# Row-half operand stacks and zero products in a first attention, and its output projection placed in the last norm

**Profile.** How to read it: one execution, slowest core, us unless ns; L and a number is a source line. 1 busy time by engine, 2 the same in 40 slices (tenths; PEclk the granted TensorE clock), 3 DMA queues, 4 the chain that set the end, 5 groups by cost and what they waited for, 6 DMA issues and landing times.

```text
span 831.9 us, 30514 instructions; the slowest of 8 cores (819.6 to 831.9 us)
## 1 busy us (share of the span) xinstructions
PE 731.2 (88%) x10528; PEld 457.1 (55%) x10528; DVE 583.0 (70%) x975; ACT 567.1 (68%) x1149; POOL 371.2 (45%) x333
## 2 busy tenths in 40 slices
PE   4779898888998998989989999899989987899974
PEld 3424333345565665756656666666656665566652
DVE  4657667507987887778878877668777785567732
ACT  3304565787788787887878868688687785568723
POOL 9503123253575544555436445364453544334430
PEclk9657999999999999999999999899999998799986
DMA  3237100017565464655546546365454754335410
GB/s 101 67 65 193 56 2 2 13 30 219 173 189 153 135 186 136 189 155 132 173 130 189 156 124 171 104 188 158 130 154 113 211 138 124 93 83 168 132 34 14
DMA packets 90653, 103.64 MB, mean 125 GB/s; under 512 B 10884, under 2 KB 80516, under 8 KB 90244
## 3 DMA queue, kind: packets, MB, share of 16 engines
q1 hardware_dynamic: 90504, 101.69, 43.9%
HBM read 24.06 MB, written 1.55 MB: 31 GB/s over the span
## 4 chain that ended last, share of the span: by engine, by line
PE 68%; issue 7%; DVE 7%; ACT 6%; DMA 5%; POOL 4%; SPq 3%; DVEq 0%; ACTq 0%; POOLq 0%
PE pqk L1265 10%; PE pattn L1344 7%; PE pscore L1316 7%; PE py L1355 7%; PE pqk L1295 6%; PE a_pacc L529 4%; DMA rinv<-rinvc 4%; PE pattn L1329 3%; PE a_pG L474 3%; PE a_pS L494 3%; PE pqk L1363 2%; PE px L1363 2%; PE px L1400 2%; DVE a_halfmax L379 2%; PE px L1379 2%
## 5 line engine op out<-in xcount | busy, mean ns | idle before, releaser
L886 POOL TENSOR_TENSOR prob<-prob,rec 128x320 f32<-128x320 f32 (+2 forms) x96 | 103.2, 1074 | 296.5 <-DVE rec L1003 296.5
L882 POOL TENSOR_TENSOR rot<-rot,swp 128x640 f32<-128x640 f32 (+5 forms) x96 | 145.8, 1519 | 17.6 <-DVE swp L967 17.6
L967 DVE TENSOR_TENSOR rot<-raw,table 128x640 f32<-128x640 f32 (+5 forms) x96 | 104.4, 1087 | 26.1 <-ACT raw L1141 26.1
L442 ACT ACTIVATE a_work<-a_pS 128x544 f32<-128x544 f32 x118 | 67.6, 624 | 66.7 <-PE a_pS L494 66.6
L978 DVE SCALAR_TENSOR_TENSOR qkn<-rinv,rot 128x640 f32<-128x640 f32 (+5 forms) x96 | 86.3, 899 | 31.2 <-DMA rinv<-rinvc 28.5
L1149 ACT ACTIVATE lnss<-pqk,epsc 128x320 f32<-128x320 f32 (+5 forms) x96 | 50.1, 522 | 82.1 <-PE pqk L1295 81.3
L985 DVE TENSOR_REDUCE negm<-pscore 128x5 f32<-128x320 f32 (+2 forms) x96 | 46.0, 479 | 66.6 <-PE pscore L1316 65.8
L1265 PE MATMUL pqk<-x_high,wqk_high 128*128 128x320 f32 (+5 forms) x192 | 78.7, 410 | 14.7 <-DVE x_low L919 11.8
L379 DVE TENSOR_REDUCE a_halfmax<-a_pG 128x1 f32<-128x512 f32 x102 | 68.3, 690 | 27.1 <-PE a_pG L474 26.5
L967 DVE TENSOR_TENSOR swp<-swp,table 128x640 f32<-128x640 f32 (+5 forms) x96 | 79.0, 823 | 8.0 <-DMA swp<-raw 7.5
L1355 PE MATMUL py<-ot,wo 128*128 128x320 f32 (+4 forms) x192 | 78.6, 493 | 1.6 <-ACT ot L1175 1.6
(11 more groups left out here) (159 smaller groups left out, 1607.4 us busy)
## 6 DMA issues: line engine op xcount, KB each, us to landing
swp<-raw SPq DMA_DIRECT2D x112, 160.0 KB, 2.3
rinv<-rinvc SPq DMA_DIRECT2D x112, 160.0 KB, 2.9
vb<-va SPq DMA_DIRECT2D x52, 192.0 KB, 2.9
raw_w<-in_w_qk SPq DMA_DIRECT2D x48, 128.0 KB, 2.5
vb<-va SPq DMA_DIRECT2D x32, 128.0 KB, 2.4
raw_w<-in_w_v SPq DMA_DIRECT2D x24, 128.0 KB, 2.4
wo<-in_w_oB SPq DMA_DIRECT2D x24, 128.0 KB, 2.9
swp<-raw SPq DMA_DIRECT2D x16, 192.0 KB, 2.9
```

What stands on the lines that cost most here:

```text
L442: nc.scalar.activation(prob[:, n % NPROB, :].rearrange("p (c n) -> p c n", c=C), chunks(score_tile(n)), ACT.Exp, scale=SCALE_A).then_inc(e ...
L882: nc.gpsimd.tensor_tensor(rot[:, u % 2, :, 0:n], rot[:, u % 2, :, 0:n], swp[:, u % 2, :, 0:n], ALU.add).then_inc(rotated, 1)
L886: nc.gpsimd.tensor_tensor(prob_view(u), prob_view(u), by_column(rec, u), ALU.mult).then_inc(prob_ready, 1)
L967: nc.vector.tensor_tensor(dst[:, u % 2, :, 0:n], src[:, u % 2, :, 0:n], table[:, which:4:2, lo:hi], ALU.mult).then_inc(done, 1)
```

**Timings so far.**

- median of 3 runs: 836.71 us (836.2 to 897.61)
- profiled execution, its own time: 833.43 us
- its span (slowest core): 831.9 us; the 8 cores 819.6 to 831.9
- PE, busy share of the span: 88%
- VectorE (DVE) / ScalarE (ACT) / GpSimd (POOL): 70% / 68% / 45%
- mean granted TensorE clock, that core: 0.943

**Computes.**

```python
xn = layernorm(x)                              # x: 4 x 1024 x 128
out = x + first_attention(xn) + layers(xn)

def first_attention(xn):                       # 16 heads of 8 dimensions
    q, k, v = rope(xn @ w_q.T), rope(xn @ w_k.T), xn @ w_v.T
    coefs = softmax(q @ k.T / sqrt(8))         # over all keys
    coefs = where(causal, coefs, 0)            # masked after the softmax
    return (coefs @ v) @ w_o.T

def layers(xn):                                # 6 times: local attention (16 heads of 64), then a gated network
    for i in range(6):
        xn = local_attention(shift(xn), window=32) + xn
        xn = gated_ffn(layernorm(shift(xn))) + xn
    return xn
```

**Modification.** It does five things.

- The stacks of the heads with odd place in their group go to rows 64 to 127, the others to rows 0 to 63, with the maximum in row 48 of each half. Products of the scores use 64 rows, those of the maxima 48.
- The scores of two heads are issued alternately, chunk by chunk, and the maxima of a pair of heads as well.
- Each stack transfer becomes two, one for each row half (in groups 0 and 1 the second half is issued by ScalarE's queue); the maxima of a group take 6 transfers where it was 5.
- Products of a zero tile of 128 rows by 512 columns are added: two ahead of every second tile of the first maxima, six and four around the first transposition, twelve ahead of the first scores, and eight products at the last norm's variance, with the mask as operand.
- The output projection of the first attention is cut in products of one group and half, spread over slots `NU + 2` to `NU + 4`; VectorE's addition of it moves from slot `NU + 2` to `NU + 5`.

```diff
 TERMS_K = [0, 1, 0, 1, 2, 0]
-SHIFT_ROW = 96
+SHIFT_ROW = len(TERMS_Q) * 8
+HALF_ROWS = 64
 EPS = 1e-5
...
+def stack_place(g, i):
+    return i % 2 * HALF_ROWS, i // 2 * NG + g
...
         epsc = sb("a_eps", [P, 1])
+        idle_in = sb("a_idle_in", [P, BANK], BF16)
...
         cos_part, sin_part, rest = (work[:, n * 2 * S:(n + 1) * 2 * S].rearrange("p (k n) -> p k n", k=2) for n in range(3))
-        qs = sb("a_qstack", [P, HA * W], BF16)
-        ks = sb("a_kstack", [P, HA * S], BF16)
+        qs = sb("a_qstack", [P, HA // 2 * W], BF16)
+        ks = sb("a_kstack", [P, HA // 2 * S], BF16)
         halfmax = sb("a_halfmax", [P, MAXIMA, KC])
...
         acc_taken = sem("a_acc_taken")
-        NDMA_STACK = 16 * 2 * len(TERMS_Q)
-        NDMA_SHIFT = 16 * (GROUP + 1)
+        NDMA_STACK = 16 * 2 * 2 * len(TERMS_Q)
+        NDMA_SHIFT = 16 * (GROUP + 2)
...
+        MAX_ORDER = [(FULL * i + block) * KC + c for pair in range(0, GROUP, 2) for block in range(FULL)
+                     for c in range(KC) for i in (pair, pair + 1)] + [(MAXIMA - 1) * KC + c for c in range(KC)]
...
                 for kt in range(KT):
-                    steps += [("max", g + 1, i) for i in range(guard_before(kt), guard_before(kt + 1))]
+                    steps += [("max", g + 1, i) for i in MAX_ORDER[guard_before(kt):guard_before(kt + 1)]]
                     if kt == KT - 2:
...
+        def part_to_stacks(queue, part, g, b):
+            queue.wait_ge(parts_out[part], 32)
+            for stack, side, terms, n in ((qs, 0, TERMS_Q, W), (ks, 1, TERMS_K, S)):
+                for t in range(len(terms)):
+                    if terms[t] == part:
+                        at = b * HALF_ROWS + DA * t
+                        rows = stack[at:at + DA, :].rearrange("r (j g n) -> r g j n", g=NG, n=n)
+                        src = part_scr[side, part, :, 0:n].rearrange("(j b g r) n -> r b g j n", b=2, g=NG, r=DA)
+                        queue.dma_start(rows[:, g], src[:, b, g]).then_inc(stacks_in[g], 16)
...
-            def part_to_stacks(part, which, heads):
-                sp.wait_ge(parts_out[part], 32)
-                for stack, side, terms, n in ((qs, 0, TERMS_Q, W), (ks, 1, TERMS_K, S)):
-                    for t in range(len(terms)):
-                        if terms[t] == part:
-                            rows = stack[DA * t:DA * t + DA, :].rearrange("r (h n) -> r h n", h=HA)
-                            src = part_scr[side, part, :, 0:n].rearrange("(h r) n -> r h n", r=DA)
-                            sp.dma_start(rows[:, heads, :], src[:, heads, :]).then_inc(stacks_in[which], 16)
-            group_heads = lambda g: slice(g, HA, NG)
-            part_to_dram(0)
-            part_to_stacks(0, 0, group_heads(0))
-            part_to_dram(1)
-            part_to_stacks(1, 0, group_heads(0))
-            part_to_dram(2)
-            part_to_stacks(2, 0, group_heads(0))
             for part in range(3):
-                part_to_stacks(part, 1, group_heads(1))
-            shift = qs[SHIFT_ROW:SHIFT_ROW + 1, :].rearrange("a (i g n) -> a g i n", g=NG, n=W)
+                part_to_dram(part)
+                part_to_stacks(sp, part, 0, 0)
+            for part in range(3):
+                part_to_stacks(sp, part, 1, 0)
+            shift = [qs[at:at + 1, :].rearrange("a (j g n) -> a g j n", g=NG, n=W) for at in (SHIFT_ROW, HALF_ROWS + SHIFT_ROW)]
+            own = negmt[GROUP * FULL:MAXIMA, :].rearrange("a (j b n) -> a b j n", b=2, n=OWN)
             for g in range(NG):
...
                 for i in range(GROUP):
-                    sp.dma_start(shift[:, g, i, 0:FULL * P], negmt[FULL * i:FULL * (i + 1), :]).then_inc(m_in, 16)
-                sp.dma_start(shift[:, g, :, FULL * P:W], negmt[GROUP * FULL:MAXIMA, :]).then_inc(m_in, 16)
+                    sp.dma_start(shift[i % 2][:, g, i // 2, 0:FULL * P], negmt[FULL * i:FULL * (i + 1), :]).then_inc(m_in, 16)
+                for b in range(2):
+                    sp.dma_start(shift[b][:, g, :, FULL * P:W], own[:, b]).then_inc(m_in, 16)
                 if g == 0:
...
                         for part in range(3):
-                            part_to_stacks(part, later, group_heads(later))
+                            for b in range(2):
+                                part_to_stacks(sp, part, later, b)
                     load_next()
...
             nc.gpsimd.memset(epsc[:, :], EPS).then_inc(eps_set, 1)
+            nc.gpsimd.memset(idle_in[:, :], 0.0).then_inc(idle_set, 1)
             nc.gpsimd.memset(qs[:, :], 0.0).then_inc(zeroed, 1)
...
+            for g in range(2):
+                for part in range(3):
+                    part_to_stacks(act, part, g, 1)
...
                     for hd in range(GROUP) if t == MAXIMA - 1 else (t // FULL,):
-                        h = head(g, hd)
+                        at, h = stack_place(g, hd)
                         rows, q0 = (slice(hd * OWN, (hd + 1) * OWN), FULL * P) if t == MAXIMA - 1 else (slice(0, P), t % FULL * P)
-                        last = nc.tensor.matmul(gbank(n)[rows, :], qs[0:SHIFT_ROW, h * W + q0:h * W + q0 + rows.stop - rows.start],
-                                                ks[0:SHIFT_ROW, h * S + c * BANK:h * S + (c + 1) * BANK], start=True, stop=True,
+                        last = nc.tensor.matmul(gbank(n)[rows, :], qs[at:at + SHIFT_ROW, h * W + q0:h * W + q0 + rows.stop - rows.start],
+                                                ks[at:at + SHIFT_ROW, h * S + c * BANK:h * S + (c + 1) * BANK], start=True, stop=True,
                                                 skip_group_check=True)
...
-            def score(g, kt, hd):
-                n = (g * KT + kt) * GROUP + hd
-                if kt == 0 and hd == 0:
+            def score(g, kt, pair):
+                if kt == 0 and pair == 0:
                     pe.wait_ge(m_in, NDMA_SHIFT * (g + 1))
-                in_last = n - LAST_GROUP
-                if in_last < 2 and n >= 2:
-                    pe.wait_ge(exped, n - 1)
-                elif in_last > 2:
-                    pe.wait_ge(exped, n - 2)
-                h = head(g, hd)
-                dst = score_tile(n)
                 for c in range(C):
-                    last = nc.tensor.matmul(dst[:, c * BANK:c * BANK + CHA], ks[:, h * S + kt * P:h * S + (kt + 1) * P],
-                                            qs[:, h * W + c * CHA:h * W + (c + 1) * CHA], start=True, stop=True)
-                last.then_inc(scored, 1)
+                    for hd in (pair, pair + 1):
+                        n = (g * KT + kt) * GROUP + hd
+                        in_last = n - LAST_GROUP
+                        if c == 0 and in_last < 2 and n >= 2:
+                            pe.wait_ge(exped, n - 1)
+                        elif c == 0 and in_last > 2:
+                            pe.wait_ge(exped, n - 2)
+                        at, h = stack_place(g, hd)
+                        last = nc.tensor.matmul(score_tile(n)[:, c * BANK:c * BANK + CHA],
+                                                ks[at:at + HALF_ROWS, h * S + kt * P:h * S + (kt + 1) * P],
+                                                qs[at:at + HALF_ROWS, h * W + c * CHA:h * W + (c + 1) * CHA], start=True, stop=True)
+                        if c == C - 1:
+                            last.then_inc(scored, 1)
...
+            def keep_busy(bank, products):
+                for _ in range(products):
+                    nc.tensor.matmul(bank, idle_in[:, 0:P], idle_in[:, :], start=True, stop=True, skip_group_check=True)
...
                     pe.wait_ge(first_used, t - GROUP + 1)
+                    if c == 0 and t % 2 == 0:
+                        keep_busy(first_tile(t)[:, 0:BANK], 2)
                 for i in range(GROUP) if t == MAXIMA - 1 else (t % GROUP,):
...
             last.then_inc(v_proj, 1)
+            pe.wait_ge(idle_set, 1)
             pe.wait_ge(rotated, 2)
...
                 first_maxima(MAXIMA - 1, c)
+            pe.wait_ge(first_used, MAXIMA - GROUP + 1)
+            keep_busy(pS1[:, 0:BANK], 6)
             g_step("turn", 0, 0)
+            keep_busy(pS1[:, 0:BANK], 4)
             for g in range(NG):
...
-                        for i in maxima[len(maxima) * lo // 8:len(maxima) * hi // 8]:
-                            g_step("max", g + 1, i)
+                        for n in maxima[len(maxima) * lo // 8:len(maxima) * hi // 8]:
+                            g_step("max", g + 1, MAX_ORDER[n])
...
                     eighths(0, 3)
+                    if g == kt == 0:
+                        keep_busy(pS1[:, 0:BANK], 12)
                     score(g, kt, 0)
-                    score(g, kt, 1)
                     eighths(3, 5)
...
                     score(g, kt, 2)
-                    score(g, kt, 3)
                     eighths(7, 8)
...
         LAST_SLOT = NU + 8
+        LAST_FFN_SCALED = NU + 5
...
                     below_maximum(soft)
-                if s == NU + C:
```

(46 more changed lines are left out.)

**Outcome.** The kernel now needs 1.7% more time.

The changed kernel is slower. Its median is 850.63 us (847.74 to 855.26, four runs) against 839.4 us for the kernel before on the same chip; the ratio is 1.0172, with a 95% interval of 1.0125 to 1.022. A second time, on another chip, the ratio was 1.0244 (1.0184 to 1.0304). Some executions of either kernel take longer, at a lower granted clock on a whole die or both; the 839.4 us take in such a one of 897.61 us, and the ratios leave them out.

What follows compares the result with a forecast made beforehand. It took TensorE, with VectorE's reductions close behind, to bound the first attention and a chain of short steps the last stretch; -5 -2 -4.5 -5 +5 +2 gave -9.5 us, so 827 us, range 815 to 840.

Steps and rivals of the forecast that it cites:

- The clock was to rise before group 0: First attention: zero products on all rows raise the clock, shortening the first maxima's end by 2 us, group 0's start by 2 to 3.
- The strongest way to the other side: First maxima stay at half clock, zero products add up to 1.8 us per pair, later ones 4, plus group 1's wait: 848 us.
- Pairing was to save 5 us in groups 0 to 2 and 2 us in group 3: First attention's scores: row halves side by side hide some 0.2 us per pair, up to 13 us of TensorE; about half shows.
- 24 more transfer issues: SyncE's queue: stack transfers ahead of the layers' loads make group 1's maxima queue behind loads, costing 5 us at its start.
- a sixth transfer of the maxima: First attention: one more transfer of the maxima costs 0.6 us in each group, 2 us in all.
- The last norm was to gain 3 us from the clock and 2 us from the projection: Last norm: half its matrix work at full clock gives about 3 us; projection leaving the end of the layers gives another 2.

**Why the prediction was wrong.**

It said 827 us, in a range of 815 to 840, so somewhat faster; the kernel became 1.7% slower, 850.63 us.

The main cause is what was done to raise TensorE's clock. Fourteen zero products (two ahead of every second tile of the first maxima) cost 12 us there and did not raise it. The second cause is the clock itself: the products on half of the rows let it fall to half (1.2 GHz) for a part of groups 1 and 2 of the first attention, which are together 10.5 us longer on the mean of the cores. On that mean the profiled execution of the changed kernel is 16.6 us longer. This is made up of 12.0 us for the fourteen products, 1.9 us between the last reduction and group 0 (where other zero products and one more transfer stand), 2.1 us for group 0, 10.5 us for groups 1 and 2 and 0.7 us for group 3, against 5.3 us by which the first maxima end earlier once the fourteen are out and 5.4 us gained behind the first attention.

The first cause is shown: without the fourteen products the first maxima ended 12 us earlier, and the mean of the cores fell from 842.7 to 830.4 us (826.1 before the change). That halved rows take the clock away is shown as well: the kernel before with nothing but its rows halved stood at 0.50 from 26 to 234 us, with TensorE busy for 97 to 100% of groups 0 to 2, and took 892.16 us, 5.2% more. The changed kernel with zero products of 128 rows among the half-row ones (and none in the first maxima) stood at 1.00 in all groups. How much of the fall in the changed kernel is due to its lower busy share (85% of group 1, where the kernel before and the one with the added products have 90%) is open, since those products restored rows and busy time at once. How much the low clock costs groups 1 and 2 is an estimate: on the core and execution on which it fell least they were 2.7 us longer than before the change, and on the mean of the cores 10.5 us in the first profile and 7.2 us in a second one, so some 4 to 8 us.

- **The clock was to rise before group 0, because the zero products among the first maxima use all rows and leave no pause, and to save 4 to 5 us: wrong, and the first step that failed.** The clock stayed at 0.50 until 62 to 64 us on every core, all through the first maxima. It rose only behind them, during or after six and four zero products in a run from 58.9 us, and group 0 began 8.7 us later instead of earlier. The strongest way to the other side named just this, but in second place. It allowed up to 1.8 us for each pair of tiles; measured are 4.7 us for a pair instead of 2.6, so 2.1 us. That its 848 us lie near the 850.63 measured is in part luck, since it has neither the low clock of groups 1 and 2 nor the shorter fill.
- **What the halved rows do to the clock later: missing.** The prediction took full clock for granted behind group 0. TensorE was indeed busy, for 36.81 us of 40.80 at full clock with products on all rows added, and for 50.31 us of 50.90 at half clock with halved rows. The Trainium skill, TensorE: Matmul & The Clock Gate, section "What's actually happening", says that the clock follows how busy TensorE has been. These runs agree for work on all rows, but with products on half of them the busy time in the profile's rows does not foretell it.
- **Pairing was to save 5 us in groups 0 to 2 and 2 us in group 3: the mechanism is there, the gain is not.** Four products of a pair take 0.41 us where nothing holds them, instead of 0.63, so the halves do run side by side. The Trainium skill, TensorE: Matmul & The Clock Gate, section "Part 3: Packing small matmuls — row/col tiling", says the same of products in different row groups. But VectorE's reductions of 0.69 us bound the key tiles, and a pair now waits for both score tiles: pairs without maxima between them are 1.73 us apart, and were 1.31 to 1.56. On the core whose clock fell least, groups 1 and 2 took 34.1 and 33.1 us; before it was 32.5 and 32.0. Group 3 took 0.7 us more.
- **24 more transfer issues were to cost 5 us at the start of group 1, and a sixth transfer of the maxima 0.6 us in each group: right in kind.** Four of the eight cores took 11 to 15 us from the copy of group 1's transposed maxima to its first exponential and the other four 7.0 to 7.3, where it was 5.9 on all. With the stacks of group 3 issued later, it was 7 us on all eight. On the mean of the cores the longer wait is 2.1 us of group 0.
- **The last norm was to gain 3 us from the clock and 2 us from the projection: right, and nearly in size.** Behind the first attention the kernel is 5.4 us shorter on the mean of the cores. The stretch behind the last subtraction of the mean fell from 19.3 to 16.4 us, and a product in it from 1.41 to 0.78 us. On all cores the clock was full there before the eight zero products began, so the rise is more likely the work of the projection's products placed ahead of them. No run takes the two apart.
- **GpSimd's fill of the stacks: not seen.** In the kernel before TensorE waited 4.29 us, from 25 to 29 us, for a bank whose reader waited on that fill. With stacks of half the size this wait is gone, and without the fourteen products the first maxima ended 5 us earlier than before the change. The chain of waits of the kernel before had begun with this fill, and I read it as a prologue that the change doesn't touch.

**What to carry to other kernels.**

Before cutting the rows of matrix products in order to run two side by side, look at what becomes of the granted clock: here 48 and 64 rows instead of 96 and 128 cost more clock than the overlap gave, while the busy share alone did not show why. Where TensorE waits, useful products that can be moved there come first: in the last norm the clock was full before any zero product ran. Of zero products, single ones ahead of every maximum did hold it at 1.00, but cost 3 us in each group more than they gave back; and between products that overlap in separate row strips two of them cost 2.1 us for each pair of tiles and raised nothing. And when a buffer changes its size, look up who fills it and who waits behind the fill.

**What the runs showed that I had not expected.**

- The size of the effect: with halved rows and no other change, TensorE was busy for 99% of a group (50.31 of 50.90 us) and the clock did not rise in groups 0 to 2.
- A third value of the granted clock. In the first profile of the changed kernel, cores 2 and 3 of one die stood at 0.81 for some 80 us in all, where cores 0 and 1 of that die had 1.00, as on core 2 in this stretch of that trace:

```profile
90.00:100.00 10.00, 8.50 (x104) 2.84 (x96) 4.47 (x9) 5.50 (x11) 0.50 (x2) 0.81 0.85 261
```

  The Trainium skill, TensorE: Matmul & The Clock Gate, section "Seeing it yourself", names a peak-current limit that takes a whole die to 13/16 of the clock, which is 0.81. The value agrees; the whole die does not, for in this trace only two of the four cores of the die show it. Core 2, one of the two, is with 853.7 us the slowest of that run; behind the first attention it takes 646.6 us, where the mean of the cores is 636.6.
- SyncE's queue issued the same transfers of `a_kstack` at 0.30 us each on core 6 and at 0.42 us on core 5 of the changed kernel. The loads for the layers began at 83.2 to 83.8 us on cores 0, 2, 4 and 6 and at 90.0 to 91.0 us on cores 1, 3, 5 and 7, the four on which the additional transfers delayed group 1. In the kernel before these loads began at 67.3 to 67.6 and at 70.0 to 70.4 us. Why the cores differ was not tried.
